# Expert products split into three fp32r products, with gathers five ahead, and routing logits with a stationary gate matrix

### What is the reference?

```python
x = x + 0.5 * ffn(layernorm(x))      # 64 experts
x = x + attn(layernorm(x))           # in_proj, conv of 4 taps, silu, dt gate, out_proj
x = x + 0.5 * ffn(layernorm(x))

def ffn(x):                          # T = 8192 tokens, D = 512, inner 384
    probs = softmax(x @ gate_w.T)                   # [T, 64]
    topk_p, topk_i = top_k(probs, 8)                # weights renormalised to sum 1
    # each expert takes the first 128 of its tokens (capacity), later ones are dropped
    g = silu(einsum("ech,eih->eci", dispatch, w_gate))
    u = einsum("ech,eih->eci", dispatch, w_up)
    y = einsum("eci,ehi->ech", g * u, w_down)
    return the sum of y over a token's experts, weighted with topk_p
```

### Which lines change?

In `experts`, gate and up become three fp32r products: ScalarE copies the weights and the transposed rows to fp32r ("hi"), VectorE subtracts to get the rest ("lo"), and TensorE adds hi x hi, hi x lo and lo x hi in PSUM. The split weights have one buffer in the first experts stage and two in the second. A gate or up part of the ring is loaded anew once it is split. Down stays fp32. The normalisation of the rows moves from VectorE to ScalarE, so the table keeps -mean x rstd in place of the mean. GpSimd's loop is written out with constant expert numbers: no copies of the token list and no small marks, and rows are fetched five experts ahead. The weighted result has four buffers in place of two. In `first_routing` the gate matrix is stationary and 512 transposed tokens move; the [64, 512] logits are copied by ScalarE and transposed back on TensorE one step later. After the first experts stage the semaphores are cleared, with a barrier.

```diff
@@ first_routing, ScalarE and TensorE
-        chosen_ps = [psum(f"chosen{b}") for b in range(2)]
+        chosen_ps = psum("chosen")
+        across_ps = psum("across_sum")
+        across = sb("across", [E, GW], F32)
...
+                def copy_across():
+                    act.wait_ge(across_done, s)
+                    wait(act, logits_done, s - 1)
+                    act.activation(across[:, :], across_ps[0:E, :], ACT.Copy).then_inc(across_made, 1)
...
-                def project(j):
-                    pe.wait_ge(xt_made, s * GT + j + 1)
-                    return tile_logits(pe, logit_ps[b], XT[b], gate_sb, KD, E, j)
+                def project():
+                    for k in range(KD):
+                        mm = pe.matmul(across_ps[0:E, :], gate_sb[:, k, :], XT[b][:, k, :],
+                                       start=k == 0, stop=k == KD - 1)
+                    mm.then_inc(across_done, 1)
...
+                def turn_back():
+                    for j in range(GT):
+                        mm = pe.transpose(logit_ps[1 - b][:, j * E:(j + 1) * E],
+                                          across[:, j * P:(j + 1) * P], ident[0:E, 0:E])
+                    mm.then_inc(logits_done, 1)
...
                 turn_xn(0)
                 turn_xn(1)
-                if not early(s):
-                    pe.wait_ge(shifted_made, s - 1)
-                project(0)
+                if not (known(s) and s == 0):
+                    wait_across()
                 turn_xn(2)
-                project(1)
+                if not (known(s) and s == 0):
+                    turn_back()
+                turn_xn(3)
                 if not early(s):
                     mask()
-                turn_xn(3)
-                project(2)
-                project(3).then_inc(logits_done, 1)
+                pe.wait_ge(xt_made, (s + 1) * GT)
+                project()
@@ experts
+    PASS = 2 * RING
+    AHEAD = RING + 1
+    RESULTS = 4
...
+        W_hi, W_lo = ([sb(f"w_{name}{k}", [P, 2 * GU], F32R) for k in range(SPLIT)] for name in ("hi", "lo"))
...
-                for part, done in enumerate((gate_done, up_done, down_done)):
+                for part, done in enumerate((*w_made, down_done)):
                     sp.wait_ge(done, e - RING + 1)
-                    ring.load(sp, e, k, part)
+                    ring.load(sp, e, k % RING, part)
@@ experts, GpSimd
-            def fetch(e, k):
-
+            def fetch(e):
+                k = e % RING
                 wait(pool, xn_made, e - RING + 1)
-                pool.tensor_copy(fetched[k][:, :], slot_token[:, bass.ds(e, 1)]).then_inc(indexed, 1)
-                pool.wait_ge(indexed, e + 1)
-                hold(e, k, 0)
...
+            def add(e):
                 wait(pool, added, e * 16)
                 pool.wait_ge(result_made, e + 1)
-                hold(e, k, 1)
...
+            for e in range(AHEAD):
+                fetch(e)
+            for e in range(E):
+                if e + AHEAD < E:
+                    fetch(e + AHEAD)
+                add(e)
@@ experts, VectorE
-            def norm(i, e, k):
...
+            def low_w(e, k, part):
+                at = columns(part)
+                dve.wait_ge(w_hi_made[part], e + 1)
+                dve.tensor_tensor(W_lo[k % SPLIT][:, at], W[k % RING][:, at], W_hi[k % SPLIT][:, at],
+                                  ALU.subtract)\
+                   .then_inc(w_made[part], 1)
...
             def body(i, k, e):
                 if not beyond(e + 2):
-                    norm(i + (k + 2) // RING, e + 2, (k + 2) % RING)
+                    low_w(e + 2, k + 2, 0)
+                    low_xt(e + 2)
                 if not beyond(e + 1):
                     mul(e + 1, k + 1)
+                if not beyond(e + 2):
+                    low_w(e + 2, k + 2, 1)
                 dve.wait_ge(down_done, e + 1)
-                wait(dve, added, (e - 1) * 16)
+                wait(dve, added, (e - RESULTS + 1) * 16)
@@ experts, ScalarE
+            def high_w(i, e, k, part):
+                at = columns(part)
+                act.wait_ge(ring.landed[part][k % RING], rounds(i, k) * ring.whole)
+                wait(act, (gate_done, up_done)[part], e - SPLIT + 1)
+                act.activation(W_hi[k % SPLIT][:, at], W[k % RING][:, at], ACT.Copy)\
+                   .then_inc(w_hi_made[part], 1)
...
             def body(i, k, e):
+                later = (i, e + 2, k + 2)
+                if not beyond(e + 2):
+                    norm(*later)
                 if not beyond(e + 1):
                     silu(e + 1, k + 1)
                 act.wait_ge(gu_turned, e + 1)
...
                 if not beyond(e + 2):
-                    copy_xt(e + 2, k)
+                    high_w(*later, 0)
+                    high_xt(e + 2)
+                    high_w(*later, 1)
@@ experts, TensorE
             def project(bank, k, part):
-                w = W[k % RING]
                 for c in range(KD):
-                    at = part * GU + c * IN
-                    mm = pe.matmul(bank[:, :], XT[k % 2][:, c, :], w[:, at:at + IN],
-                                   start=(c == 0), stop=(c == KD - 1))
+                    at = slice(part * GU + c * IN, part * GU + (c + 1) * IN)
+                    high, low = W_hi[k % SPLIT][:, at], W_lo[k % SPLIT][:, at]
+                    pe.matmul(bank[:, :], xt_hi[:, c, :], high, start=c == 0, stop=False)
+                    pe.matmul(bank[:, :], xt_hi[:, c, :], low, start=False, stop=False)
+                    mm = pe.matmul(bank[:, :], xt_lo[:, c, :], high, start=False, stop=c == KD - 1)
                 return mm
```

More of the change, by code:

```diff
@@ L186, in build_program @@
                 far.close()
-                experts(nc, x_rows, tab1, x1, ring, T, E, D, KD, IN, KI, ident, slot_token, "a")
+                experts(nc, x_rows, tab1, x1, ring, T, E, D, KD, IN, KI, ident, slot_token, "a", 1)
             mixer(nc, x1, x2, out_rows, tab2, counts2, group, count_rows, NG, KD, MC, R, PAST, E, D, L, T, mixer_w,
@@ L192, in build_program @@
                 find_slots(nc, T, E, marks, cnt2, counts2, slot_token, ring, "b")
-            experts(nc, x2, tab2, out_rows, ring, T, E, D, KD, IN, KI, ident, slot_token, "b")
+            experts(nc, x2, tab2, out_rows, ring, T, E, D, KD, IN, KI, ident, slot_token, "b", 2, last=True)
 class Marks:
@@ L266, in first_routing @@
         neg_mean = [sb(f"neg_mean{b}", [P, GT], F32) for b in range(2)]
-        shift = [sb(f"shift{b}", [P, GT], F32) for b in range(2)]
         kept = [sb(f"kept{b}", [P, GT, 2], F32) for b in range(2)]
@@ L286, in first_routing @@
         xt_made = sem("xt_made")
+        across_done = sem("across_done")
+        across_made = sem("across_made")
         logits_done = sem("logits_done")
@@ L428, in body @@
                        .then_inc(exp_made, 1)
+                def copy_across():
+                    act.wait_ge(across_done, s)
+                    wait(act, logits_done, s - 1)
+                    act.activation(across[:, :], across_ps[0:E, :], ACT.Copy).then_inc(across_made, 1)
+                if known(s) and s == STEPS:
+                    copy_across()
                 if not over(s):
@@ L458, in turn_xn, with wait_across @@
                     mm.then_inc(turned, 1)
-                def project(j):
-                    pe.wait_ge(xt_made, s * GT + j + 1)
-                    return tile_logits(pe, logit_ps[b], XT[b], gate_sb, KD, E, j)
+                def project():
[3 more added lines that the diff above has]
+                    mm.then_inc(across_done, 1)
+                def wait_across():
+                    pe.wait_ge(across_made, s)
+                    if not early(s) and not (known(s) and s == 2):
+                        pe.wait_ge(shifted_made, s - 2)
+                def turn_back():
[3 more added lines that the diff above has]
+                    mm.then_inc(logits_done, 1)
                 def mask():
                     pe.wait_ge(chosen_made, s - 1)
-                    wait(pe, counts_read[b], i - 1)
-                    count_mask(pe, chosen_ps[b], rt[b], marks).then_inc(chosen_turned, 1)
+                    if not (known(s) and s == 2):
+                        pe.wait_ge(counts_read[1 - b], i - 1 + b)
+                    count_mask(pe, chosen_ps, rt[b], marks).then_inc(chosen_turned, 1)
                 if over(s):
+                    if s == STEPS:
+                        wait_across()
+                        turn_back()
                     mask()
@@ L770, in _, with experts @@
             add_slots(E // QUAD - 1)
-def experts(nc, src, table, dst, ring, T, E, D, KD, IN, KI, ident, slot_token, tag):
+def experts(nc, src, table, dst, ring, T, E, D, KD, IN, KI, ident, slot_token, tag, SPLIT, last=False):
     GU = KD * IN
+    PASS = 2 * RING
+    AHEAD = RING + 1
+    RESULTS = 4
     with ExitStack() as ctx:
@@ L783, in psum @@
```

(130 more changed lines are left out.)

20 lines of the change are left out of this document (10 added, 10 removed).

### Where does the old version spend its time?

How to read it: one execution, slowest core, us unless ns; L and a number is a source line. 1 busy time by engine, 2 the same in 40 slices (tenths; PEclk the granted TensorE clock), 3 DMA queues, 4 the chain that set the end, 5 groups by cost and what they waited for, 6 DMA issues and landing times. The chain is left out here.

```text
span 2848.9 us, 38037 instructions
## 1 busy us (share of the span) xinstructions
PE 2636.4 (93%) x11266; PEld 1867.2 (66%) x11266; DVE 1459.7 (51%) x3275; ACT 1162.5 (41%) x1987; POOL 837.1 (29%) x1204
## 2 busy tenths in 40 slices
PE   7968999999959999999999999999999499999997
PEld 7965555555547777777777777777777355555554
DVE  6853222222256777786776867767876412222221
ACT  5631111111136566565665655656655011111111
POOL 1203545545411112112121111221121044454453
PEclk6558999999979999999999999999999599999999
DMA  7868999999821011110011110111100689999996
GB/s 239 259 170 274 341 344 343 342 340 344 255 67 45 1 49 49 46 48 26 24 48 46 48 41 9 48 48 46 48 33 6 200 262 343 342 340 337 342 343 182
DMA packets 256292, 478.54 MB, mean 168 GB/s; under 512 B 44993, under 2 KB 45249, under 8 KB 255809
## 3 DMA queue, kind: packets, MB, share of 16 engines
q1 hardware_dynamic: 213194, 368.21, 37.5%
q0 software_dynamic: 43008, 109.34, 14.0%
HBM read 401.65 MB, written 92.57 MB: 173 GB/s over the span
## 5 line engine op out<-in xcount | busy, mean ns | idle before, releaser
L1549 PE MATMUL c_chunk<-c_xt_hi,w_in_hi 128*128 128x512 f32 x1024 | 415.8, 406 | 6.3 <-ACT c_temp L1446 4.5
L1550 PE MATMUL c_chunk<-c_xt_lo,w_in_hi 128*128 128x512 f32 x1024 | 408.4, 399 | 0.0
L1551 PE MATMUL c_chunk<-c_xt_hi,w_in_lo 128*128 128x512 f32 x1024 | 407.6, 398 | 0.0
L1537 POOL TENSOR_TENSOR c_gated<-c_gated,c_silu_z 128x512 f32<-128x512 f32 x128 | 166.9, 1304 | 549.7 <-ACT c_silu_z L1461 549.3
L1237 DVE SCALAR_TENSOR_TENSOR c_temp<-c_xs,c_taps,c_temp 128x512 f32<-128x512 f32 x384 | 287.3, 748 | 40.5 <-ACT c_temp L1446 29.4
L1549 PEld LDWEIGHTS c_chunk<-c_xt_hi,w_in_hi 128*128 128x128 f32 x1024 | 195.1, 191 | 53.9 <-ACT c_temp L1446 6.9
L1551 PEld LDWEIGHTS c_chunk<-c_xt_hi,w_in_lo 128*128 128x128 f32 x1024 | 194.7, 190 | 47.7
L1550 PEld LDWEIGHTS c_chunk<-c_xt_lo,w_in_hi 128*128 128x128 f32 x1024 | 195.1, 190 | 44.1
L62 POOL TENSOR_TENSOR c_rstd<-c_mv,minus_half 128x4 f32<-128x4 f32 x32 | 40.2, 1257 | 615.7 <-DVE c_neg_mean L1296 591.7
L1591 PE MATMUL c_out<-c_w_out_hi,c_half_hi 128*128 128x512 f32 x512 | 206.8, 404 | 12.9 <-ACT c_half_hi L1382 12.9
L1592 PE MATMUL c_out<-c_w_out_lo,c_half_hi 128*128 128x512 f32 x512 | 201.7, 394 | 0.0
(11 more groups left out here) (209 smaller groups left out, 5158.6 us busy)
## 6 DMA issues: line engine op xcount, KB each, us to landing
ma_w<-moe_w SPq DMA_DIRECT2D x576, 256.0 KB, 4.4
mb_w<-moe_w SPq DMA_DIRECT2D x576, 256.0 KB, 4.5
r_x<-x SPq DMA_DIRECT2D x16, 1024.0 KB, 5.5
x<-x SPq DMA_DIRECT2D x16, 1024.0 KB
c_x<-x SPq DMA_DIRECT2D x16, 1024.0 KB, 5.5
x<-c_x POOLq DMA_DIRECT2D x16, 1024.0 KB, 4.8
out<-c_x POOLq DMA_DIRECT2D x16, 1024.0 KB, 7.0
w_stage<-w_in SPq DMA_DIRECT2D x16, 256.0 KB, 5.6
```

The source lines that it names most:

```text
L1537: pool.tensor_tensor(gated[:, m, :], gated[:, m, :], silu_z[m % 2][:, :], ALU.mult)\
L1549: pe.matmul(bank, a[0], b[0], start=start, stop=False)
L1550: pe.matmul(bank, a[0], b[1], start=False, stop=False)
L1551: return pe.matmul(bank, a[1], b[0], start=False, stop=stop)
```

### What were the times without the change?

| | before |
|---|---|
| median of 3 runs | 2859.18 us (2855.95 to 2861.52) |
| profiled execution, its own time | 2850.45 us |
| span of the profile | 2848.9 us |
| TensorE matmul busy | 2636.4 us (93%) |
| VectorE busy | 1459.7 us (51%) |
| ScalarE busy | 1162.5 us (41%) |
| GpSimd busy | 837.1 us (29%) |
| moved by DMA | 478.54 MB, mean 168 GB/s |

### What was predicted before the run?

It took TensorE and the transfers as both full in the expert stages, with the transfers setting the pace afterwards. 31 us a stage, 62 in both, plus 12 from routing made 74 us: 2785 us, range 2735 to 2845.

### Faster or slower?

Faster: a run takes 2.3% less time than it did.

The changed kernel takes 2793.17 us (median of 4, 2787.55 to 2797.42) against 2857.56 us (median of 4 in the same comparison): the ratio is 0.9772, 95% interval 0.9751 to 0.9794, so it is faster by 64 us. The profiled execution took 2787.55 us, its span is 2786.0 us, 62.9 us shorter than that of before.

A forecast was written before the change was run, and what follows sets the result against it.

The forecast's parts named there:

- TensorE needs 7.6 us an expert after the split: Expert stages: TensorE falls from 8.4 to some 7.6 us an expert, as gate and up give back 0.9 us.
- Subtraction and copy fit beside TensorE: Experts: the split adds about 5.3 us of work each to VectorE and ScalarE, which fits beside TensorE.
- The transfers set the pace afterwards: Expert stages: after the split the transfers set the pace, 60 x 8.3 us or about 500, against 540.
- A DMA share of 1.04 of the 16 engines' time means hardly any headroom: Expert stages before the change: share 1.04 at 341 GB/s, weight loads alone 1.05 at 395, so hardly any headroom.
- 7.95 us an expert and so 31 us a stage: Expert stages: the pace becomes 7.95 us an expert, gaining 31 us a stage and 62 us in both.
- Constants shorten GpSimd's chain of adds: Experts: GpSimd waited 153 us in one stage for the add before; constant expert numbers shorten that chain.
- the way to the other side: Routing loses 1.5 us in each of 16 steps at half clock, late adds hold experts at 8.5: 2885 us; slower 0.09.
- 12 us from the routing: Routing: wider logits' products take 12 us off, with the transposes back and one more stop at the copies included.

### Why was the prediction right, and which of its steps missed?

The direction came out, and the size nearly: 74 us forecast, 64 us measured (ratio 0.9772, 0.9751 to 0.9794), 2793 us in a range of 2735 to 2845. That the sum came so near is in part luck, since errors in its terms partly cancel: the pace of the experts was a little better than forecast, the ends of the stages were left out, and the routing gave less.

The main cause: gate and up in three fp32r products took TensorE from 8.4 to 7.5 us an expert, and TensorE had been full in both expert stages. With the split alone undone, and all other parts of the change kept, the stages went back to 597 and 602 us (596 and 604 before), the kernel to 2835.8 us (ratio 0.9942 to the kernel before), and TensorE was busy 300 of 300 us. But the split does not pay without the earlier gathers: with a lead of three experts in place of five and nothing else changed, the kernel took 3032.9 us, slower than before by 6.4% (6.0 to 6.8). A lead of four was not run.

- TensorE needs 7.6 us an expert after the split: held. A product of 384 columns follows the last at 0.17 us, a gate takes 2.1 us, and with 27% of an expert's bytes left out the stage ran at 7.5 us an expert with TensorE full. (The forecast's own rows, 2.7 and 2.15 us for each of gate and up, give back 1.1 us and not its 0.9.) The Trainium skill, "FP8 and Floating Point Precision", section "TensorE Precision Notes", counts four passes for true FP32; the trace agrees, with 0.64 us for an fp32 product of 384 columns (eight records, two to a product, in 2.58 us) against 0.17 us.
- Subtraction and copy fit beside TensorE: held; VectorE is busy 189 and ScalarE 175 of 300 us. The 5.3 us an expert put on each engine was too much: two subtractions of 1.76 us and one of 0.68 are 4.2 us of VectorE, and two copies of 1.48 us are 3.0 us of ScalarE.
- The transfers set the pace afterwards: held. With the down weights of all but four experts not loaded, 27% of an expert's bytes, the kernel took 2728.0 us and TensorE was full; with the adds in two independent chains the rate stayed at 361 to 362 GB/s and the pace at 8.0 us.
- A DMA share of 1.04 of the 16 engines' time means hardly any headroom: this step failed. The rate rose from 341 to 361 GB/s at a share of 1.06, and with fewer bytes the share was still 0.97 at 284 GB/s. The wait of the load queue (which issues the weight loads) for free ring buffers was the gauge: 173 us in 400 before, 15 us after, 224 us with fewer bytes. So the pace under the transfers was 8.1 us in 400 to 700 us and not 8.3. The Trainium skill, "DMA: Bandwidth & Descriptors", section "Specifications", gives about 358 GB/s from HBM to one core; the 361 GB/s of the mixed stage lies near it, but weight loads alone ran at 395 GB/s here, and the measurement decides.
- 7.95 us an expert and so 31 us a stage: 24 and 30 us were measured, though the pace was a little better, 7.9 and 7.8 us from the first result to the last, worth 35 and 40 us. The sum had no term for the ends of a stage, and they grew by 11 and 10 us. About half of that is the add: four result buffers let the adds fall behind, and the first stage's last add now starts 8.0 us after the end of its last result (756.57 against 748.59 us), where it was 2.7 us before (789.83 against 787.14). With two buffers the profiled stages were 30 and 33 us shorter than before. The forecast's working does not lead to 7.95 either: 60 experts at 8.3 us against 540 us are 42 us a stage, and no term takes that to 31.
- Constants shorten GpSimd's chain of adds: this step failed as a source of gain. GpSimd waited longer for the add that went before (219.5 us in the first stage, 153.3 in the old kernel), and without the split its new loop left the stages as long as they had been.
- The lead of the gathers was not in the prediction at all, nor in the way to the other side, and it is the part that a loss could have come from. ScalarE's order puts the normalisation of expert e + 2 ahead of the silu of e + 1, so rows that come late stop TensorE too. With the lead of three, gather, normalisation, ScalarE's copies, VectorE's subtractions, result and add close a loop of about 20 us over two experts (adds that wait for their result start at 515.98 and 536.05 us), 10.2 us each.
- 12 us from the routing: 7 us were measured. Fewer and wider products cut the TensorE time of the logits (the routing's scores) from 108.4 to 80.6 us, and TensorE's granted clock rose from 0.60 to 0.85 of the full speed, but what that saved went into waiting: TensorE stands for ScalarE's copies (18.4 us ahead of the products), while VectorE has the same 134 to 136 us of work in 190. What ends a step there now was not tried by a run.

### What carries over to other kernels?

Read the room in the transfers from the queue that issues them, from its waits for free buffers and the time to landing, before the busy share. When work moves to an engine that works in order, follow what that engine waits for first: a gather that comes late now holds all that stands behind it. A faster stage needs its prefetch counted anew, in experts between a gather's issue and its first use, with everything that must be done before the issue. And what is gained in the pace is not yet the gain of the stage: here 35 and 40 us between the first result and the last became 24 and 30 us, as the start and the end of each stage grew.

### What did the runs show of the hardware?

GpSimd's small work took longer beside VectorE's subtraction of two SBUF tensors. With GpSimd's old loop put back (copies of the token list, gathers three ahead), copies of 128x1 took 2.2 us next to it and 0.76 to 0.77 us ten microseconds later, with VectorE idle. The timeline of that run:

```profile
501.57 2.23 POOL L925 COPY ma_stored<-slot_token 128x1 int32 x1
...
502.01 1.76 DVE L944 TENSOR_TENSOR ma_w_lo<-ma_w,ma_w_hi 128x1536 fp32r<-128x1536 f32 x1 [2.44 <-ACT ma_w_hi L996]
...
510.92 0.77 POOL L925 COPY ma_stored<-slot_token 128x1 int32 x1
```

The Trainium skill, "GPSIMD Engine Reference", section "8. Key points", says that GpSimd shares its SBUF interfaces with VectorE, and that instructions with two SBUF inputs contend; these rows agree. Over 250 to 850 us of that run, 48 copies beside a subtraction took 1.76 to 2.32 us and 62 without VectorE work beside them 0.76 to 0.80 us. The instructions that issue the gathers did not always follow: that of the token rows mostly took 1.01 us beside a subtraction in this run, but 1.86 to 2.47 us with the lead of three alone, where it took 0.98 us without one.
